# Attention on one core: loads of one tile each become loads of a whole batch on another queue

### Which function is being tuned?

```python
# x, f: (32, 512, 512) float32; stage: (32,) int32; embed: (6, 512) float32
bias = embed[stage][..., None]                      # one number per query row
q = x + bias
attn = einsum('bsd,btd->bst', q, f)
attn = softmax(attn, axis=-1)
out = x + einsum('bst,btd->bsd', attn, f)
```

### What was edited?

The host lays out x and f (and their transposes) so that one partition's data of a whole batch is contiguous (8 KB). Keys, queries, values and residual of a batch become one transfer of 1 MB each, and their rings of eight tiles become two buffers of one batch. These loads, and the bias rows from the third batch on, are issued by ScalarE inside its steps; SyncE keeps the moves, the stores and a few early loads. In the first batch keys and queries still come tile by tile, keys from ScalarE's queue and queries from SyncE's, and the start's loads and splits stand in another order. The bias product of the first batch becomes a split product too, and nine idle matmuls ahead of it become five ahead and two behind. On GpSimd the low values now precede the bias addition.

```diff
...
@@ -18,35 +18,34 @@
 LEAD_BIAS, LEAD_Q_HI, LEAD_Q_LO = 4, 3, 2
 LEAD_V_HI, LEAD_V_LO = 2, 1
 LAG_SUM, LAG_PT, LAG_O, LAG_STORE = 1, 2, 3, 4
-LOAD_K, LOAD_Q, LOAD_V, LOAD_X = 8, 6, 5, 2
...
     def sb(name, shape, dt=F32):
         return nc.alloc_sbuf_tensor(name, shape, dt)
-    q_sb = sb("q_sb", [P, 8, C, P])
-    k_sb = sb("k_sb", [P, 8, S])
-    v_sb = sb("v_sb", [P, 8, D])
-    x_sb = sb("x_sb", [P, 8, D])
+    q_sb = sb("q_sb", [P, 2, C, C, P])
+    k_sb = sb("k_sb", [P, 2, C, S])
+    v_sb = sb("v_sb", [P, 2, C, D])
+    x_sb = sb("x_sb", [P, 2, C, D])
...
     rows_stored = sem("rows_stored")
     bias_loaded = [sem(f"bias_loaded{n}") for n in range(2)]
-    q_loaded = [sem(f"q_loaded{n}") for n in range(8)]
-    k_loaded = [sem(f"k_loaded{n}") for n in range(8)]
-    v_loaded = [sem(f"v_loaded{n}") for n in range(8)]
-    x_loaded = [sem(f"x_loaded{n}") for n in range(8)]
+    first_k_loaded = [sem(f"first_k_loaded{n}") for n in range(C)]
+    first_q_loaded = [sem(f"first_q_loaded{n}") for n in range(C)]
+    k_loaded = [sem(f"k_loaded{n}") for n in range(2)]
+    q_loaded = [sem(f"q_loaded{n}") for n in range(2)]
+    v_loaded = [sem(f"v_loaded{n}") for n in range(2)]
...
         return 0 <= UNROLL * m + c < N if isinstance(m, int) else True
+    def is_start(m, c, last):
+        return isinstance(m, int) and UNROLL * m + c <= last
+    def load(eng, dst, src, b0, m, loaded):
+        eng.dma_start(dst, src[2 * m + b0, :, :, :]).then_inc(loaded, 16)
     def run_steps(eng, step, first=0):
...
-                load_queries(m, c + LOAD_Q)
-                load_values(m, c + LOAD_V)
-                load_keys(m, c + LOAD_K)
-                load_residual(m, c + LOAD_X)
-                if c % C == 1:
-                    load_bias(m, c // C + 2)
             sp.dma_start(stage_i[:, :], stage.rearrange("(n b) -> n b", n=1).broadcast_to([STAGES, B])
                          ).then_inc(stage_loaded, 16)
             sp.dma_start(embed_sb[:, :], embed).then_inc(embed_loaded, 16)
-            load_keys(0, 0)
-            load_queries(0, 0)
...
+                sp.dma_start(q_sb[:, 0, j, :, :], x_t[0, :, j, :, :]).then_inc(first_q_loaded[j], 16)
+            load(sp, k_sb[:, 1, :, :], f_t, 1, 0, k_loaded[1])
             sp.wait_ge(rows_ready, 1)
             sp.dma_start(scratch, rows_sb[:, :]).then_inc(rows_stored, 16)
-            load_values(0, 3)
             sp.wait_ge(exp_done, 1)
             move_probabilities(0, 0)
-            load_keys(0, 6)
-            load_queries(0, 4)
-            load_keys(0, 7)
-            load_values(0, 4)
-            load_queries(0, 5)
+            load(sp, q_sb[:, 1, :, :, :].rearrange("p j n s -> p j (n s)"), x_t_rows, 1, 0, q_loaded[1])
             sp.wait_ge(rows_stored, 16)
+            sp.dma_start(bias[:, 1, :, :], scratch[1:2, :].broadcast_to([P, S])).then_inc(bias_loaded[1], 16)
             sp.wait_ge(exp_done, 2)
             move_probabilities(0, 1)
-            load_bias(0, 1)
-            load_residual(0, 0)
-            load_residual(0, 1)
-            sp.wait_ge(klo_done, 2)
-            sp.wait_ge(q_ready, C - FIRST_Q)
-            for c in range(2):
-                load_queries(0, c + LOAD_Q)
-                load_values(0, c + LOAD_V)
-                load_keys(0, c + LOAD_K)
-                load_residual(0, c + LOAD_X)
-            load_bias(0, 2)
+            load(sp, v_sb[:, 1, :, :], f_p, 1, 0, v_loaded[1])
             run_steps(sp, step, first=2)
             for n in range(4):
                 sp.wait_ge(stored[n], 16 * N // 4)
...
+                b, j = c // C, c % C
+                if is_start(m, c, C - 1):
+                    pool.wait_ge(bias_loaded[0], 16)
+                    pool.wait_ge(first_q_loaded[j], 16)
+                elif j == 0:
+                    wait(pool, bias_loaded[b % 2], m, 16, 16 * (b // 2 + 1))
+                    wait(pool, q_loaded[b % 2], m, 16, 16 * ((b + 1) // 2))
+                tile = q_sb[:, b % 2, j, :, :]
+                rows = bias[:, b % 2, j, :].rearrange("p (n s) -> p n s", n=1).broadcast_to([P, C, P])
+                pool.tensor_tensor(tile, tile, rows, ALU.add).then_inc(q_ready, 1)
             def low_values(m, c):
                 if not exists(m, c):
                     return
                 half, n = c // C % 2, c % C
...
+                    low_values(m, c + LEAD_V_LO)
                 add_bias(m, c + LEAD_BIAS)
-                low_values(m, c + LEAD_V_LO)
-            add_bias(0, FIRST_Q)
+            add_bias(0, 2)
             low_values(0, 0)
             add_bias(0, 3)
+            for n in range(1, C):
+                low_values(0, n)
             run_steps(pool, step)
...
-                if isinstance(m, int) and UNROLL * m + c < FIRST_Q:
+                if is_start(m, c, FIRST_Q - 1):
                     wait(act, first_q_ready, 0, 0, c + 1)
                 else:
...
                 b, n = c // C, c % C
-                wait(act, k_loaded[c % 8], m, 16, 16 * (c // 8 + 1))
+                if is_start(m, c, C - 1):
+                    act.wait_ge(first_k_loaded[n], 16)
+                elif n == 0:
+                    wait(act, k_loaded[b % 2], m, 16, 16 * ((b + 1) // 2))
+                    wait(act, scores_done, m, 8, 4 * (b - 1))
...
-                if n == 0:
+                    wait(act, v_loaded[b % 2], m, 16, 16 * (b // 2 + 1))
                     wait(act, values_done, m, 8, 4 * (b - 1))
...
             def step(m, c):
                 exponentials(m, c)
                 high_probabilities(m, c - LAG_PT)
-                high_keys(m, c + LEAD_K_HI)
+                if is_start(m, c, 1):
+                    if c == 1:
+                        for n in range(C, C + LEAD_K_HI - 2):
+                            high_keys(0, n)
+                else:
+                    high_keys(m, c + LEAD_K_HI)
                 high_queries(m, c + LEAD_Q_HI)
-                high_values(m, c + LEAD_V_HI)
+                b, phase = c // C, c % C
+                if phase == 0 and exists(m, c + 2 * C):
+                    wait(act, klo_done, m, 8, c + C)
+                if phase == 1 and exists(m, c):
+                    wait(act, out_done, m, 8, c - 1 - C)
+                if phase == 1 and exists(m, c + 2 * C):
+                    wait(act, q_ready, m, 8, c - 1 + C - FIRST_Q)
+                if phase == 2 and exists(m, c + 2 * C):
+                    wait(act, qlo_done, m, 8, c + 2)
+                if phase == 3 and exists(m, c + 2 * C):
+                    wait(act, vlo_done, m, 8, c + 1)
+                if not is_start(m, c + LEAD_V_HI, C - 1):
+                    high_values(m, c + LEAD_V_HI)
+                if phase == 0 and exists(m, c + 2 * C):
+                    load(act, k_sb[:, b % 2, :, :], f_t, b + 2, m, k_loaded[b % 2])
+                if phase == 1 and exists(m, c):
+                    load(act, x_sb[:, b % 2, :, :], x_p, b, m, x_loaded[b % 2])
+                if phase == 1 and exists(m, c + 2 * C):
+                    act.dma_start(bias[:, b % 2, :, :], scratch[bass.ds(2 * m + b + 2, 1), :].broadcast_to([P, S])
+                                  ).then_inc(bias_loaded[b % 2], 16)
+                if phase == 2 and exists(m, c + 2 * C):
+                    load(act, q_sb[:, b % 2, :, :, :].rearrange("p j n s -> p j (n s)"), x_t_rows, b + 2, m,
+                         q_loaded[b % 2])
+                if phase == 3 and exists(m, c + 2 * C):
+                    load(act, v_sb[:, b % 2, :, :], f_p, b + 2, m, v_loaded[b % 2])
+            for n in range(C):
+                act.dma_start(k_sb[:, 0, n, :], f_t[0, :, n, :]).then_inc(first_k_loaded[n], 16)
+            load(act, v_sb[:, 0, :, :], f_p, 0, 0, v_loaded[0])
+            act.wait_ge(embed_loaded, 16)
+            act.activation(embed_hi[:, :], embed_sb[:, :], ACT.Copy).then_inc(embed_hi_done, 1)
             high_keys(0, 0)
+            high_queries(0, 0)
             high_keys(0, 1)
-            high_queries(0, 0)
+            act.activation(bias[:, 0, :, :], ps_bias[:, :], ACT.Copy).then_inc(bias_loaded[0], 16)
             high_keys(0, 2)
-            act.wait_ge(bias_in_psum, 1)
-            act.activation(bias[:, 0, :, :], ps_bias[:, :], ACT.Copy).then_inc(bias_loaded[0], 16)
+            high_queries(0, 1)
             high_keys(0, 3)
-            high_queries(0, 1)
             act.wait_ge(rows_in_psum, 1)
             act.activation(rows_sb[:, :], ps_rows[:B, :], ACT.Copy).then_inc(rows_ready, 1)
-            high_values(0, 0)
-            high_values(0, 1)
             high_queries(0, 2)
-            high_keys(0, 4)
-            high_keys(0, 5)
+            for n in range(C):
+                high_values(0, n)
             run_steps(act, step)
         @block.vector
         def _(dve):
             def add_first_bias(c, rows):
-                dve.wait_ge(q_loaded[c], 16)
-                dve.tensor_tensor(q_sb[:, c, :, :], q_sb[:, c, :, :],
```

(129 more changed lines are left out.)

### What did one profiled run look like?

One profiled execution on the slowest core, in us unless ns is written; L12 is line 12 of the kernel. 1 busy time (PEld: TensorE's weight loads), 2 busy tenths in 40 slices (PEclk: granted clock), 3 DMA queues, 4 the chain that ended last, 5 costly groups with the idle time before them and its releaser, 6 DMA issues.

```text
span 749.0 us, 12641 instructions
## 1 busy us (share of the span) xinstructions
PE 717.9 (96%) x3085; PEld 581.7 (78%) x3085; DVE 571.7 (76%) x904; ACT 376.5 (50%) x771; POOL 377.7 (50%) x260
## 2 busy tenths in 40 slices
PE   8399999999999999999999999999999999999998
PEld 5278888888787887778787878787788788787786
DVE  5368778888778777887788778787778777778764
ACT  4445545454554554645555554554555454554541
POOL 3364445455456455555555555545546455545530
PEclk9689999999999999999999999999999999999999
DMA  6778899898999999999898888888999999988873
GB/s 214 262 225 285 297 282 295 283 298 284 295 291 286 294 288 293 292 297 292 277 305 289 290 297 282 292 291 294 291 293 298 275 305 288 293 285 288 276 231 112
DMA packets 170439, 209.78 MB, mean 280 GB/s; under 512 B 18962, under 2 KB 84498, under 8 KB 170424
## 3 DMA queue, kind: packets, MB, share of 16 engines
q1 hardware_dynamic: 170424, 209.61, 87.1%
HBM read 142.36 MB, written 33.62 MB: 235 GB/s over the span
## 4 chain that ended last, share of the span: by engine, by line
PE 37%; SPq 37%; issue 10%; DMA 6%; POOL 5%; ACT 3%; DVE 1%; POOLq 0%; ACTq 0%; DVEq 0%
SPq L189 20%; PE ps_o L490 19%; PE ps_s L490 18%; SPq L194 4%; SPq L172 3%; SPq L163 3%; POOL v_lo L292 3%; SPq L177 3%; SPq L168 3%; DMA k_sb<-in_fside_t 3%; POOL q_sb L285 2%; DMA q_sb<-in_x_t 2%; DMA pb_sb<-p_sb 1%; ACT p_sb L351 1%; SPq L182 1%
## 5 line engine op out<-in xcount | busy, mean ns | idle before, releaser
L285 POOL TENSOR_TENSOR q_sb<-q_sb,bias 128x512 f32<-128x512 f32 x126 | 167.8, 1332 | 331.7 <-DMA q_sb<-in_x_t 316.2
L292 POOL TENSOR_TENSOR v_lo<-v_sb,v_hi 128x512 fp32r<-128x512 f32 x128 | 214.2, 1674 | 16.7 <-ACT v_hi L336 16.6
L490 PE MATMUL ps_o<-v_lo,pT_hi 128*128 128x512 f32 x512 | 203.1, 397 | 14.5 <-POOL v_lo L292 14.2
L326 ACT ACTIVATE k_hi<-k_sb 128x512 fp32r<-128x512 f32 x128 | 80.7, 631 | 254.0 <-DMA k_sb<-in_fside_t 196.1
L490 PE MATMUL ps_o<-v_hi,pT_hi 128*128 128x512 f32 x512 | 200.8, 392 | 6.8 <-DVE pT_lo L391 6.5
L490 PE MATMUL ps_s<-k_hi,q_hi 128*128 128x512 f32 x512 | 201.0, 393 | 4.9 <-DVE q_lo L391 4.4
L490 PE MATMUL ps_s<-k_hi,q_lo 128*128 128x512 f32 x512 | 201.0, 393 | 0.0
L490 PE MATMUL ps_s<-k_lo,q_hi 128*128 128x512 f32 x512 | 200.8, 392 | 0.0
L490 PE MATMUL ps_o<-v_hi,pT_lo 128*128 128x512 f32 x512 | 200.3, 391 | 0.0
L429 DVE STREAM_TRANSPOSE ps_pT<-pb_sb 128x512 f32<-128x512 f32 x128 | 92.7, 724 | 74.3 <-DMA pb_sb<-p_sb 74.0
L391 DVE TENSOR_TENSOR q_lo<-q_sb,q_hi 128x512 fp32r<-128x512 f32 x128 | 143.6, 1122 | 0.2
(11 more groups left out here) (28 smaller groups left out, 292.8 us busy)
## 6 DMA issues: line engine op xcount, KB each, us to landing
k_sb<-in_fside_t SPq DMA_DIRECT2D x128, 256.0 KB, 4.3
q_sb<-in_x_t SPq DMA_DIRECT2D x128, 256.0 KB, 2.9
v_sb<-in_fside SPq DMA_DIRECT2D x128, 256.0 KB, 3.3
pb_sb<-p_sb SPq DMA_DIRECT2D x512, 64.0 KB, 3.1
x_sb<-in_x SPq DMA_DIRECT2D x128, 256.0 KB, 4.7
out<-o_sb SPq DMA_DIRECT2D x128, 256.0 KB, 2.7
bias<-bias_rows SPq DMA_DIRECT2D x31, 256.0 KB, 4.8
bias_rows<-rows_sb SPq DMA_DIRECT2D x1, 64.0 KB, 2.9
```

The source lines that it names most:

```text
L285: pool.tensor_tensor(q_sb[:, c % 8, :, :], q_sb[:, c % 8, :, :], rows, ALU.add).then_inc(q_ready, 1)
L292: pool.tensor_tensor(v_lo[:, half, n, :], v_sb[:, c % 8, :], v_hi[:, half, n, :].bitcast(F32), ALU.subtract).then_inc(vlo_done, 1)
L326: act.activation(k_hi[:, b % 2, n, :], k_sb[:, c % 8, :], ACT.Copy).then_inc(khi_done, 1)
L490: last = pe.matmul(bank, lhs, rhs, start=(n == 0), stop=(n == len(terms) - 1))
```

### How long did it take before?

| | us |
|---|---|
| median of 3 runs (lowest, highest) | 751.1 (749.59, 753.68) |
| the profiled execution, its time | 750.92 |
| the profiled execution, its span | 749.0 |
| TensorE (PE) busy, of the span | 717.9 (96%) |
| VectorE (DVE) busy | 571.7 (76%) |
| GpSimd (POOL) busy | 377.7 (50%) |
| ScalarE (ACT) busy | 376.5 (50%) |

### What was expected?

The prediction took TensorE to bound the steady part, with more lost at the start. It summed 751 us less 10 (start) less 10 (steady part) to about 731 us, 8 times in 10 between 723 and 743.

### What happened to the run time?

The kernel now needs 3.3% less time.

The kernel after takes 726.2 us (median of 4 runs, 725.55 to 728.83), the kernel before 751.9 us (4 runs, 749.59 to 753.68): ratio 0.967, 95% interval 0.963 to 0.970. The profiled executions have spans of 727.0 and 749.0 us, 22.0 us apart; the one of after was the slowest of its four (728.83 us), the one of before (750.92 us) lies under its median, so the traces explain a little less than the medians show.

A forecast was written before the change was run, and what follows sets the result against it.

The forecast's parts named there:

- Time, 731 us in 723 to 743: Whole kernel: 751 us less 10 less 10, about 731 us, 8 times in 10 between 723 and 743.
- TensorE bounds the steady part, and its gaps can be closed: Steady part: TensorE starts 443 matmuls per 100 us, drops to 433 from 150 us on; 11.5 us of waits removable.
- Steady gain of 8 to 11 us, from GpSimd's new order and fewer waits for loads: Steady part: v_lo goes ahead of the bias addition, one addition in four waits for a load; removes 8 to 11 us.
- 11.5 us as the most that the steady part could give: Steady part: TensorE's waits on GpSimd's v_lo, behind a bias addition waiting for a query tile, total 11.5 us.
- Start gives 8 to 12 us: Start: bias rows issued at about 19 us, first value product at about 29 us; 8 to 12 of 19 us return.
- Low values ready at the first value product: Start: the first value product, at about 29 us, finds its four v_lo already made; TensorE had waited 2.73 us.
- ScalarE has room for the issues: ScalarE's steps: five more issues a batch, about 0.5 us each, in an engine half idle.
- Whole-batch buffers arrive late (762 us): Steady loads, counter-case: 1 MB transfers 1 us late in 31 batches add 31 us; slower by over 0.5% given 0.08.

### Why was the prediction right on the time and wrong on the cause?

The main cause of the gain is that SyncE no longer issues nine transfers per step. A step is one tile, 24 matmuls of TensorE. Before, SyncE's work took about 5.6 us per step against 5.44 us of these matmuls; it waited for an engine only 1.3 us in 650, so every load was issued late, and in the steady part TensorE lost 17 of the 22 us that separate the traces. With nothing but the residual loads moved to ScalarE, the kernel before fell from 751.2 to 731.9 us and every gap of TensorE's steady part was gone.

- **Time, 731 us in 723 to 743:** measured 726.2 us. In range, with a gain of 25.7 where 20 was forecast. That is partly luck: the sum was 10 us from the steady part and 10 from the start, the traces show 17.1 and 4.8, and the two errors point in opposite directions.
- **TensorE bounds the steady part, and its gaps can be closed:** half right. 443 matmuls per 100 us is the most that TensorE starts, and it was reached. But the loss had another bound, SyncE's issuing, that the chain of waits showed (SPq 37%) and the prediction did not read.
- **Steady gain of 8 to 11 us, from GpSimd's new order and fewer waits for loads:** this step failed, in cause and in size. With the new order alone the kernel went from 751.2 to 748.5 us, and 18 waits on v_lo became 18 on pT_lo. With the old order kept and one issue per step taken off SyncE it took 731.9 us, and all gaps of the steady part went. The wait that the prediction named was real (GpSimd waited 300 us in all for query tiles, from 50 to 700 us), but what made it cost time was that SyncE's step was longer than TensorE's: with the residual loads moved GpSimd still waited 233 us for query tiles, and TensorE lost nothing there.
- **11.5 us as the most that the steady part could give:** mis-sized. From the scores of tile 6 to the last scores, 243 products of 2.72 us take 661 us at full rate, and the kernel before took 679.7: it lost 18.7 us. A gap between matmuls shows in the idle time only beyond the modelled end of the last one (0.39 us, where the next could start after 0.227 us), and a restart was slower (0.34 us to the next start). That is about 0.28 us more per gap, 5 us for the 18 gaps that counted 11.5; some 2 us stay without an account.
- **Start gives 8 to 12 us:** mis-sized, measured 4.8 us. The issue of the bias rows came at about 20 us as said. The landing was expected at about 25 us and came at 27.5: three 1 MB transfers (keys of the third batch, queries and values of the second) shared the engines with them, which moved 343 GB/s from 22 to 32 us. From there ScalarE also issued a residual load and bias rows ahead of the exponentials (1.1 us): from GpSimd's first bias addition to the value product it took 4.55 us, and 3.85 us in the kernel where SyncE issued all steady loads. The first value product began at 32.1 and not 29 us, after 9.5 us without a matmul, and the granted clock was 0.50 (1.2 GHz) from 32.0 to 37.8 us, so that product took 5.3 and not 2.72 us; the forecast had no term for this. With the third batch's keys issued a step later, the product began 1.1 us earlier.
- **Low values ready at the first value product:** right; the wait of 2.73 us there is gone.
- **ScalarE has room for the issues:** right in the steady part. It is 50% busy before and after, and with each 1 MB load cut into four of 256 KB, 17 issues a batch in place of 5, the kernel took 728.0 us and had no gap there. At the start the issues were in the way: the 4.55 us from the bias addition to the value product became 6.0 us with the loads so cut.
- **Whole-batch buffers arrive late (762 us):** did not happen. GpSimd waited for queries three times in the whole run, 13.4 us, of which 1.5 us came after 50 us.

The Trainium skill, "DMA: Bandwidth & Descriptors", section "Issuing engines are not separate DMA queues", says that issuing from several engines saves only the sequencer's time to start the transfer, "which is usually small relative to the DMA itself". The runs agree that bandwidth hardly moved (290 and 295 GB/s from 50 to 700 us); here that small time, per step and not per transfer, was what the kernel waited for.

The Trainium skill, "Perfetto Trace Analysis", section "What "DMA-bound" means", names a DMA sequencer whose track is solid with DMA slices as a bound of its own. The trace before agrees in the main: SyncE waited 1.3 us in 650, though its records fill only 4.2 of the 5.6 us of a step. The page adds that large descriptors are what matters then. Here it was enough to take one issue per step off SyncE, with the rows left at 2 KB: 731.9 us. What longer rows alone would have given on the queue that was the bound, no run here shows.

### What carries over to other kernels?

Before explaining which tile comes late, look at the queue that issues the loads: if it hardly ever waits for an engine, its time per step is the bound, and whatever TensorE waits for last may be only where it shows. Compare the length of its step with that of the bounding engine, and take one issue off it to test this. Moving or merging a few issues, until they fit in the bounding engine's step, can give most of what a new layout gives: one issue per step moved gave 19 of 26 us here. Reckon lost TensorE time in matmul starts per stretch, not in idle time.

### What was not expected of the hardware?

- In the steady part the issue of a load takes SyncE about the same whether it moves 1 MB (0.37 us) or 256 KB (0.33 us), each in 128 rows, and each 64 KB move of 32 partitions takes it longer, about 0.62 us (2.49 us for four). With what lies between the records, one residual load less freed 0.45 us of SyncE's step.
- The moves landed in 3.1 us (median) where they shared SyncE's queue with the 1 MB loads, and in 6.2 us where the loads came from ScalarE's queue. With 256 KB loads on ScalarE's queue it was 5.3 us. With 256 KB loads, and only the residual ones on ScalarE's queue, it was 3.4 us. So with most of the loads on a second queue the small transfers were slower, not faster. The cause stays open.
- At the start the kernel with all steady loads on SyncE had tile 6 begun at 45.8 us, 3.5 us before the change itself. Holding back the third batch's keys alone gave 1.9 us. Of the rest, 0.7 us can be seen between GpSimd's first bias addition and the value product, where ScalarE then issues no loads; the remainder stays open.
